# Two attention layers on Trainium2: the image weights of layer 1 kept whole in fp32, three probability buffers, and a new list of steps

### What is the reference?

```python
def layer(x, text, ip, Wq, Wk, Wv, Wk_ip, Wv_ip, Wout, bout):   # x: 32 x 112 x 320, context: 32 x 375 x 512
    q, k, v = heads(x @ Wq), heads(text @ Wk), heads(text @ Wv)
    out = softmax(q @ k.T / 4) @ v
    ip_k, ip_v = heads(ip @ Wk_ip), heads(ip @ Wv_ip)
    scores = q @ ip_k.T / 4
    # layer 0: text = context[:, :77], ip = the other 298 tokens; scores += 0.5 * sem, the result is scaled by a row factor
    # layer 1: text = context[:, :367], ip = the last 8 tokens; scores += mask of boxes
    out = out + softmax(scores) @ ip_v
    return out @ Wout + bout + x
```

### What was edited?

1. `k_ip1` and `v_ip1` are no longer split. They are loaded whole into `w_whole`, and ipk and ipv are four fp32 products each, where they were twelve fp32r products. The image tokens `ip_in` have a buffer of their own, and their own split (step "ip") is gone.
2. `w_hi` and `w_lo` hold six weights, not eight; `prob` has three buffers, not two, in the room.
3. Waits that came from shared room are gone or looser (`wo` waits for the sixth weight; the stacking of layer 1's queries, the masks and the first image keys no longer wait for ipv or the last split).
4. The list ORDER is new. Only its parts that matter are shown.

```diff
-PLACE = {"k_text0": 0, ..., "v_text1": 5, "k_ip1": 6, "v_ip1": 7}
+PLACE = {"k_text0": 0, "k_ip0": 1, "k_text1": 2, "v_ip0": 3, "v_text0": 4, "v_text1": 5}
+WHOLE = ("k_ip1", "v_ip1")
...
-        w_hi = sb("w_hi", [P, KD, len(WEIGHTS) * C], F32R)
-        w_lo = sb("w_lo", [P, KD, len(WEIGHTS) * C], F32R)
+        w_hi = sb("w_hi", [P, KD, len(PLACE) * C], F32R)
+        w_lo = sb("w_lo", [P, KD, len(PLACE) * C], F32R)
+        w_whole = sb("w_whole", [P, len(WHOLE), KD, C])
+        ip_in = sb("ip_in", [P, KD, B * IP1])
...
-        prob = sb("prob", [P, 2, NT * GROUP_W])
+        prob = sb("prob", [P, 3, NT * GROUP_W])
...
             if b == 0 and lay == 1:          # stack_q
-                queue.wait_ge(*freed(0, "ipv", 1))
...
                 if kind == "wo":
-                    sp.wait_ge(*split_done(len(WEIGHTS) - 1))
+                    sp.wait_ge(*split_done(len(PLACE) - 1))
...
-                elif kind == "load" and step[1] < len(LOADS):
-                    load_weight(step[1])
+                elif kind == "load":
+                    w = step[1]
+                    sp.dma_start(w_whole[:, w], weights[WHOLE[w]]).then_inc(whole_loaded[w], 16)
...
-                dst = prob[0:CT, n % 2, c * GROUP_W:(c + 1) * GROUP_W]
+                dst = prob[0:CT, n % 3, c * GROUP_W:(c + 1) * GROUP_W]
...
-                        act.wait_ge(pv_full, n - 1)
+                        act.wait_ge(pv_full, n - 2)
...
-                if c == 0 and n >= 2:        # sums, VectorE
-                    dve.wait_ge(pv_full, n - 1)
+                if c == 0 and n >= 3:
+                    dve.wait_ge(pv_full, n - 2)
...
                     if b == 0:               # "kip", GpSimd
                         pool.wait_ge(*freed(0, "ipkT", 1))
-                        pool.wait_ge(*split_done(len(WEIGHTS) - 1))
...
             def image_tokens(b, step, name):
-                weight_split(0, name)
-                pe.wait_ge(ip_lo_done, 1)
+                w = WHOLE.index(name)
+                pe.wait_ge(whole_loaded[w], 16)
+                pe.wait_ge(ip_loaded, 16)
                 t = claim(b, *step)
-                product(t[0:IPN, 0:C], [term for k in range(KD) for term in parts(
-                    ip_hi[:, k, :], ip_lo[:, k, :], weight(w_hi, name, k, a), weight(w_lo, name, k, a))])\
+                product(t[0:IPN, 0:C], [(ip_in[:, k, :], w_whole[:, w, k, :]) for k in range(KD)])\
                     .then_inc(full(b, *step), 1)
```

The list from its start to the first exponential, before and after ("0.ks.0.j" is on GpSimd's queue here, "0.weight.5" has a part on ScalarE and one on GpSimd):

```diff
-0.warm.0 0.ctx.0.0 0.weight.0 0.qs.0.0 0.ctx.0.1 0.ks.0.0 0.ks.0.1 0.ctx.0.2 0.weight.1 0.ks.0.3 0.weight.2 0.kt.0 0.gram.0 0.k.0.0 0.k.0.1 0.qs.0.2
-0.weight.3 0.q.0 0.k.0.2 0.masks.0 0.qs.0.1 0.weight.4 0.v.0.0 0.tp.0 0.mask.1 0.tpn.0 0.v.0.1 0.begin.v.0.2 0.tpT.0 0.max.0.0 0.max.0.1 0.qs.0.3
-0.v.0.2 0.sem.0 0.max.0.8 0.begin.v.0.3 0.load.13 0.semT.0 0.begin.k.1.0 0.ip.1 0.max.0.9 0.max.0.2 0.max.0.3 0.ks.0.2 0.begin.k.1.1 0.max.0.10
-0.weight.5 0.max.0.11 0.v.0.3 0.max.0.4 0.max.0.5 0.k.1.0 0.aux.1 0.max.0.6 0.max.0.7 0.k.1.1 0.max.0.16 0.load.12 0.max.0.17 0.begin.v.1.0 0.max.0.18
-0.aux.0 0.mT.0.0 0.weight.6 0.begin.v.1.1 0.max.0.19 0.load.14 0.load.15 0.max.0.12 1.next 0.max.0.13 0.v.1.0 0.max.0.14 0.ones.0 0.v.1.1 0.exp.0.0.0
+0.ctx.0.0 0.warm.0 0.ks.0.0 0.ctx.0.1 0.ks.0.1 0.weight.0 0.ctx.0.2 0.weight.1 0.kt.0 0.gram.0 0.weight.2 0.k.0.0 0.k.0.1 0.weight.3 0.q.0 0.k.0.2
+0.weight.4 0.v.0.0 0.qs.0.1 0.tp.0 0.v.0.1 0.tpT.0 0.weight.5 0.begin.v.0.2 0.begin.v.0.3 0.tpn.0 0.v.0.2 0.masks.0 0.qs.0.0 0.qs.0.2 0.sem.0
+0.max.0.0 0.v.0.3 0.mask.1 0.max.0.1 0.max.0.8 0.qs.0.3 0.max.0.9 0.begin.k.1.0 0.max.0.2 0.semT.0 0.max.0.3 0.max.0.10 0.begin.k.1.1 0.max.0.11
+0.max.0.4 0.max.0.5 0.k.1.0 0.max.0.6 0.max.0.7 0.k.1.1 0.begin.v.1.1 0.mT.0.0 0.max.0.16 0.max.0.17 0.begin.v.1.0 0.max.0.18 0.max.0.19 0.v.1.0
+0.load.0 0.max.0.12 0.ones.0 0.v.1.1 0.exp.0.0.0 0.max.0.13 0.exp.0.0.1 0.exp.0.0.2 0.max.0.14 0.max.0.15 0.v.1.2 0.exp.0.1.0 0.exp.0.1.1 0.pv.0.0
...
+1.next 0.mT.0.1 0.load.1 0.exp.0.1.2 0.ks.0.2 0.exp.0.2.0 0.ipk.1 0.exp.0.2.1 0.ks.0.3 0.wo.0 0.exp.0.2.2 0.wq.1 0.pv.0.1 0.exp.0.3.0 0.ks.1.0
...
```

More of the change, by code:

```diff
@@ L43 @@
 WEIGHTS = ["k_text0", "k_ip0", "k_text1", "v_ip0", "v_text0", "v_text1", "k_ip1", "v_ip1"]
-PLACE = {"k_text0": 0, "k_ip0": 1, "k_text1": 2, "v_ip0": 3, "v_text0": 4, "v_text1": 5, "k_ip1": 6, "v_ip1": 7}
+PLACE = {"k_text0": 0, "k_ip0": 1, "k_text1": 2, "v_ip0": 3, "v_text0": 4, "v_text1": 5}
+WHOLE = ("k_ip1", "v_ip1")
 ORDER = """
-0.warm.0 0.ctx.0.0 0.weight.0 0.qs.0.0 0.ctx.0.1 0.ks.0.0 0.ks.0.1 0.ctx.0.2 0.weight.1 0.ks.0.3 0.weight.2 0.kt.0 0.gram.0 0.k.0.0 0.k.0.1 0.qs.0.2
-0.weight.3 0.q.0 0.k.0.2 0.masks.0 0.qs.0.1 0.weight.4 0.v.0.0 0.tp.0 0.mask.1 0.tpn.0 0.v.0.1 0.begin.v.0.2 0.tpT.0 0.max.0.0 0.max.0.1 0.qs.0.3
@@ L54 @@
-0.v.0.2 0.sem.0 0.max.0.8 0.begin.v.0.3 0.load.13 0.semT.0 0.begin.k.1.0 0.ip.1 0.max.0.9 0.max.0.2 0.max.0.3 0.ks.0.2 0.begin.k.1.1 0.max.0.10
-0.weight.5 0.max.0.11 0.v.0.3 0.max.0.4 0.max.0.5 0.k.1.0 0.aux.1 0.max.0.6 0.max.0.7 0.k.1.1 0.max.0.16 0.load.12 0.max.0.17 0.begin.v.1.0 0.max.0.18
-0.aux.0 0.mT.0.0 0.weight.6 0.begin.v.1.1 0.max.0.19 0.load.14 0.load.15 0.max.0.12 1.next 0.max.0.13 0.v.1.0 0.max.0.14 0.ones.0 0.v.1.1 0.exp.0.0.0
-0.max.0.15 0.exp.0.0.1 0.exp.0.0.2 0.v.1.2 0.exp.0.1.0 0.mT.0.1 0.exp.0.1.1 0.weight.7 0.wo.0 0.pv.0.0 0.exp.0.1.2 0.exp.0.2.0 0.ipk.1 0.exp.0.2.1
@@ L58 @@
[L58 to L89, removed]
@@ L90 @@
-3.pv.1.2 3.exp.1.4.0 3.exp.1.4.1 3.exp.1.4.2 2.hsT.1 3.pv.1.3 3.qs.1.1 3.pv.1.4 3.oT.1.0 3.oT.1.1 3.oT.1.2 2.out.1 3.hsT.1 2.store.1 3.out.1 3.store.1
-2.fill.7.324 3.qs.1.3
+0.ctx.0.0 0.warm.0 0.ks.0.0 0.ctx.0.1 0.ks.0.1 0.weight.0 0.ctx.0.2 0.weight.1 0.kt.0 0.gram.0 0.weight.2 0.k.0.0 0.k.0.1 0.weight.3 0.q.0 0.k.0.2
+0.weight.4 0.v.0.0 0.qs.0.1 0.tp.0 0.v.0.1 0.tpT.0 0.weight.5 0.begin.v.0.2 0.begin.v.0.3 0.tpn.0 0.v.0.2 0.masks.0 0.qs.0.0 0.qs.0.2 0.sem.0
+0.max.0.0 0.v.0.3 0.mask.1 0.max.0.1 0.max.0.8 0.qs.0.3 0.max.0.9 0.begin.k.1.0 0.max.0.2 0.semT.0 0.max.0.3 0.max.0.10 0.begin.k.1.1 0.max.0.11
@@ new lines @@
+0.max.0.4 0.max.0.5 0.k.1.0 0.max.0.6 0.max.0.7 0.k.1.1 0.begin.v.1.1 0.mT.0.0 0.max.0.16 0.max.0.17 0.begin.v.1.0 0.max.0.18 0.max.0.19 0.v.1.0
+0.load.0 0.max.0.12 0.ones.0 0.v.1.1 0.exp.0.0.0 0.max.0.13 0.exp.0.0.1 0.exp.0.0.2 0.max.0.14 0.max.0.15 0.v.1.2 0.exp.0.1.0 0.exp.0.1.1 0.pv.0.0
+1.next 0.mT.0.1 0.load.1 0.exp.0.1.2 0.ks.0.2 0.exp.0.2.0 0.ipk.1 0.exp.0.2.1 0.ks.0.3 0.wo.0 0.exp.0.2.2 0.wq.1 0.pv.0.1 0.exp.0.3.0 0.ks.1.0
+0.exp.0.3.1 0.exp.0.3.2 0.pv.0.2 0.exp.0.4.0 0.exp.0.4.1 0.exp.0.4.2 0.residual.0 0.ks.1.1 0.pv.0.3 0.ipkT.1 0.masked 0.pv.0.4 0.aux.1 0.oT.0.0
@@ new lines @@
+0.aux.0 1.ctx.0.0 0.oT.0.1 1.ctx.0.1 0.oT.0.2 0.ipv.1 0.ks.1.2 1.ctx.0.2 1.kt.0 0.extra 0.hsT.0 1.v.0.0 0.out.0 1.q.0 0.xT.1 0.kip 1.k.0.0 0.qs.1.3
+0.q.1 1.k.0.1 0.ks.1.3 1.k.0.2 1.v.0.1 1.qs.0.0 1.tp.0 0.max.1.0 1.tpn.0 0.max.1.8 1.begin.v.0.2 1.gram.0 0.max.1.2 1.qs.0.3 0.max.1.10 1.v.0.2
+0.qs.1.1 1.tpT.0 0.max.1.4 1.begin.v.0.3 0.qs.1.0 0.max.1.6 1.v.0.3 0.max.1.16 1.sem.0 1.ks.0.3 0.max.1.18 0.qs.1.2 0.mT.1.0 1.qs.0.1 1.begin.k.1.0
+0.max.1.12 0.max.1.14 1.k.1.0 1.begin.k.1.1 0.mT.1.1 1.max.0.0 1.max.0.1 0.exp.1.0.0 1.k.1.1 0.exp.1.0.1 0.exp.1.0.2 1.max.0.8 1.qs.0.2 1.max.0.9
@@ new lines @@
+1.max.0.2 0.exp.1.1.0 0.exp.1.1.1 1.ks.0.0 0.exp.1.1.2 1.max.0.3 0.pv.1.0 1.max.0.10 0.exp.1.2.0 0.exp.1.2.1 1.max.0.11 0.exp.1.2.2 1.max.0.4
+1.max.0.5 1.ks.0.2 0.pv.1.1 1.max.0.6 0.exp.1.3.0 1.max.0.7 1.max.0.16 0.pv.1.2 1.mT.0.0 1.max.0.17 0.exp.1.3.1 0.exp.1.3.2 1.max.0.18 1.max.0.19
+1.ks.1.0 1.semT.0 0.exp.1.4.0 1.max.0.12 0.exp.1.4.1 1.max.0.13 0.exp.1.4.2 1.max.0.14 0.pv.1.3 1.max.0.15 1.exp.0.0.0 1.exp.0.0.1 0.pv.1.4 1.mT.0.1
+1.extra 1.exp.0.0.2 1.exp.0.1.0 0.oT.1.0 1.ks.1.3 1.exp.0.1.1 0.oT.1.1 1.ks.1.2 1.exp.0.1.2 1.v.1.0 1.exp.0.2.0 0.oT.1.2 2.next 1.pv.0.0 1.masked
@@ new lines @@
+1.pv.0.1 1.ks.1.1 1.exp.0.2.1 1.exp.0.2.2 1.exp.0.3.0 1.begin.v.1.1 0.hsT.1 1.exp.0.3.1 1.exp.0.3.2 1.v.1.1 1.exp.0.4.0 1.ks.0.1 1.exp.0.4.1
+1.exp.0.4.2 0.out.1 1.pv.0.2 1.kip 1.pv.0.3 0.store.1 1.pv.0.4 1.qs.1.1 2.qs.0.1 2.qs.0.2 1.oT.0.0 1.residual.0 2.qs.0.0 1.oT.0.1 1.oT.0.2 2.q.0
+1.hsT.0 1.v.1.2 2.ctx.0.0 2.ctx.0.1 1.out.0 2.ctx.0.2 2.kt.0 1.xT.1 2.k.0.0 1.q.1 2.k.0.1 2.k.0.2 2.v.0.0 2.tp.0 1.max.1.0 1.qs.1.3 1.max.1.8 2.tpn.0
+2.gram.0 2.ks.0.3 1.max.1.2 1.max.1.10 2.tpT.0 2.begin.v.0.1 2.sem.0 1.qs.1.0 1.max.1.4 1.max.1.6 2.ks.0.2 2.begin.k.1.0 1.max.1.16 2.v.0.1 1.max.1.18
@@ new lines @@
+2.begin.v.0.2 1.max.1.12 2.begin.k.1.1 1.qs.1.2 1.mT.1.0 2.ks.0.1 1.max.1.14 2.k.1.0 2.ks.0.0 2.v.0.2 1.mT.1.1 2.max.0.0 2.max.0.1 2.k.1.1 2.semT.0
+2.max.0.8 2.max.0.9 2.max.0.2 1.exp.1.0.0 2.begin.v.0.3 1.exp.1.0.1 2.max.0.3 2.v.0.3 2.max.0.10 1.exp.1.0.2 2.max.0.11 1.exp.1.1.0 2.max.0.4
+1.exp.1.1.1 2.max.0.5 1.pv.1.0 2.max.0.6 1.exp.1.1.2 1.exp.1.2.0 1.exp.1.2.1 2.qs.0.3 2.max.0.7 2.max.0.16 1.pv.1.1 1.exp.1.2.2 1.exp.1.3.0 2.max.0.17
```

(52 more changed lines are left out.)

### What did one profiled run look like?

The page is one execution under the profiler, slowest core; times in us unless marked ns, Lnnn a source line. Parts: engine busy times, 40 slices in busy tenths (PEclk is TensorE's granted clock), DMA queues, the critical chain, the costliest instruction groups (busy, mean ns, idle before and its releaser), DMA issues.

```text
span 288.4 us, 7296 instructions; the slowest of 8 cores (285.6 to 288.4 us)
## 1 busy us (share of the span) xinstructions
PE 275.2 (95%) x2858; PEld 244.0 (85%) x2858; DVE 185.5 (64%) x573; ACT 137.7 (48%) x311; POOL 60.6 (21%) x109
## 2 busy tenths in 40 slices
PE   7898898999999999999999999999999998889997
PEld 4697788778999889899999989898999977677875
DVE  2847488672448897854397868662689884118733
ACT  1545525862422676834323767652131385426650
POOL 0904644400166000000490000002470001040000
DMA  6995862458666106536571115213780003650001
GB/s 169 292 270 157 219 121 55 172 166 212 144 162 163 44 11 181 130 76 178 133 177 49 43 33 133 69 45 88 162 191 3 2 4 85 128 135 3 4 2 40
DMA packets 22052, 32.10 MB, mean 111 GB/s; under 512 B 5596, under 2 KB 17338, under 8 KB 22011
## 3 DMA queue, kind: packets, MB, share of 16 engines
q1 hardware_dynamic: 17442, 22.66, 29.5%
q0 software_dynamic: 3552, 7.83, 12.5%
...
## 4 chain that ended last, share of the span: by engine, by line
PE 78%; ACT 7%; DMA 7%; DVE 5%; issue 2%; POOL 0%; SPq 0%; DVEq 0%; ACTq 0%; POOLq 0%
PE ring_banks L1016 41%; PE outputs_pair L1169 10%; PE ring_banks L1130 8%; PE ring_banks L1146 8%; PE ring_banks L1026 6%; DMA prob<-in_w_v_ip_dram 4%; ACT prob L609 3%; DMA prob<-in_w_k_text_dram 3%; PE outputs_pair L1130 2%; PE ring_banks L1278 2%; DVE prob L819 1%; DVE k_lo L772 1%; PE ring_banks L1260 1%; ACT w_hi L538 1%; DMA q_st<-q_lo 1%
## 5 line engine op out<-in xcount | busy, mean ns | idle before, releaser
L1016 PE MATMUL ring_banks<-w_hi,ctx_hi 128*125 128x320 f32 (+1 forms) x128 | 41.8, 326 | 2.7 <-DVE w_lo L724 1.3
L1146 PE MATMUL ring_banks<-q_st,k_st 103*125 103x224 f32 x240 | 40.7, 286 | 0.3 <-DVE k_lo L772 0.2
L1130 PE MATMUL ring_banks<-k_st,q_st 96*112 96x376 f32 (+1 forms) x130 | 37.5, 357 | 2.3 <-issue 1.5
L1016 PE MATMUL ring_banks<-w_lo,ctx_hi 128*125 128x320 f32 (+1 forms) x128 | 39.6, 309 | 0.0
L1016 PE MATMUL ring_banks<-w_hi,ctx_lo 128*125 128x320 f32 (+1 forms) x128 | 39.5, 309 | 0.0
L1169 PE MATMUL outputs_pair<-prob,val 125*17 125x112 f32 x1280 | 37.3, 260 | 1.3 <-ACT prob L609 1.0
L819 DVE TENSOR_TENSOR prob<-ring_banks,semT 125x448 f32<-125x448 f32 x60 | 34.1, 617 | 6.5 <-PE ring_banks L1146 5.9
L1146 PEld LDWEIGHTS ring_banks<-q_st,k_st 103*125 103x125 f32 x240 | 33.9, 188 | 4.7 <-issue 3.1
L609 ACT ACTIVATE prob<-prob 125x448 f32<-125x448 f32 x60 | 32.5, 578 | 10.7 <-DVE prob L819 10.6
L807 DVE CUSTOM_DVE_ANT_0 ring_banks<-ring_banks,sem_f 112x298 f32<-112x298 f32 x80 | 37.3, 466 | 0.0
L615 ACT ACTIVATE prob<-ring_banks 125x448 f32<-125x448 f32 x60 | 29.7, 545 | 13.0 <-PE ring_banks L1146 9.9
...
## 6 DMA issues: line engine op xcount, KB each, us to landing
...
```

Source lines behind the costliest of these rows:

```text
L1016: last = nc.tensor.matmul(dst, *terms[t], start=(t == 0), stop=(t == n - 1))
L1130: last = nc.tensor.matmul(t[0:S, 0:TP], q_st[place][0:rows, p, r * S:r * S + S], k_st[place][0:rows, p, :], start=True, stop=True)
L1146: last = nc.tensor.matmul(t[0:CT, r * PAIR_W:r * PAIR_W + PAIR_W], k_st[place][0:K_EXP, p, c * CT:c * CT + CT], q_st[place][0:K_EXP, p, :] ...
```

### How long did it take before?

| what | before |
|---|---|
| median of 3 runs | 290.36 us |
| profiled execution, its own time | 290.2 us |
| its span (slowest core; cores 285.6 to 288.4 us) | 288.4 us |
| TensorE busy | 275.2 us (95%), 2858 matmul records |
| VectorE busy | 185.5 us (64%) |
| ScalarE busy | 137.7 us (48%) |
| GpSimd busy | 60.6 us (21%) |
| granted TensorE clock, every core | 1.00 |

### Did it help?

The edit cost 0.75% of the run time.

The change makes the kernel slower. In runs side by side it takes 292.92 us (median of 9, 291.69 to 294.53), the kernel before 290.66 us (median of 9); the ratio is 1.0075, with a 95% interval of 1.0052 to 1.0098.

What follows compares the result with a forecast made beforehand. TensorE was taken to bound the kernel, busy 139.16 of 140 us from 65 to 205 us. From 290.4 us, plus 1.0 and minus 3.0, with 1 us given back by the start, came 289.4 us, range 287.6 to 291.2 us.

Steps and rivals of the forecast that it cites:

- At most 0.8 us to win: 65 to 205 us: TensorE is busy 139.16 of 140 us, so buffer, waits and order can win at most 0.8 us.
- The image products cost 0.8 to 1.3 us more: Image products: eight fp32 products, up to 4.8 us, replace 24 fp32r ones of about 3.5 us; plus 0.8 to 1.3 us.
- About 1.5 us of the idle time between 45 and 65 us would go: 45 to 65 us: of TensorE's 1.7 us idle, 1.5 us was expected to go.
- about 1 us from 229 us on: From 229 us on: about 1 us of TensorE's idle time was expected to go; 229 to 245 us held 1.2 us.
- 0.5 us of the rest: Elsewhere in the kernel: half a microsecond of the remaining idle time was expected to go.
- The third probability buffer: Exponentials: could run one group further ahead; TensorE's waits for probabilities are 1.0 us in all.
- The way to slower: Start: layer 0's last key stackings behind the sixth split make maxima 2 to 3 us late; 291.6 us; slower overall 0.31.

### Why the kernel got slower, and where the prediction failed

The main cause is the place of one transfer. The new list issues the load of the last batch's context, 752 KB, at 179 us instead of 134 us, among the stackings of keys, and TensorE then stands still for 0.2 to 2.1 us at 183 to 188 us on seven of eight cores, in the midst of matmuls that wait for nothing. With only this load put back to its old place the kernel took 290.60 us (median of 9), 0.999 of the kernel before (0.9965 to 1.0014), where the whole change is at 1.0075 (1.0052 to 1.0098). With it put back and 960 KB that nothing uses loaded at the late place, it took 293.27 us (median of 9), 1.0073 (1.0037 to 1.0108). So it is the traffic there, and not what it carries. The place alone is not enough: with the same load issued at about 179 us in the old list the kernel took 291.05 us, 1.001 (0.9986 to 1.0034), and TensorE didn't stop.

What it holds up is, by the rows, TensorE's instructions. Without the load a block of the instruction queue (0.02 MB) passes 4.6 to 5.1 us before TensorE comes to this matmul, on every core. With it, on the slowest core, none passes from 176 to 184 us and one at 185.0 us, 0.7 us before TensorE comes there, with the DMA engines at a share of 1.1. On all seven cores that stop, TensorE goes on 2.4 to 2.9 us after the block, and the shorter before TensorE's arrival the block passes, the longer the stop; the core whose block came 3.1 us ahead doesn't stop. The Trainium skill ("Runtime: NRT & Kernel Launch", section "Instruction fetch mechanics") has each engine's instructions streamed in blocks of 16 KiB through a DMA queue of their own, and calls the cost mostly hidden. The trace agrees with the size of the block, 0.02 MB; that the cost is hidden holds for the kernel before, and not here, where it is up to 2.1 us. That TensorE waits for this block is inferred from that match on seven cores, and on five more with the unused load (2.5 to 3.0 us); no record names the wait, and what the 2.4 to 3.0 us between block and matmul are spent on stays open. Why the late load does no harm in the old list is argued only: its blocks come at most about 2 us late there.

The slowest core pays twice. On core 4 the granted clock fell from 1.00 to 0.50, the 1.2 GHz level, behind a stall of 2.13 us, and twelve matmuls took 3.03 us that take 1.77 us at full clock. Some core was below the full clock in 8 of 9 runs of the changed kernel and in 5 of 9 with the unused load, against 1 of 10 with the load put back and 1 of 24 of the kernel before. It also happened in 2 of 10 runs with the late load in the old list and in 3 of 10 with the new data in the old list, so the fall goes with the stall more often than without it, and isn't tied to it. The metric is the slowest of eight cores, and one of them nearly always had it: the slowest core lost 2.1 us, the median core 0.8 us. The Trainium skill ("TensorE: Matmul & The Clock Gate", section "What's actually happening") says that activity releases a throttle that is there by default. The trace agrees for this core, whose clock fell behind the stop and was back at 1.00 from 194 us on; but with the unused load a stall of 2.41 us left the clock at full speed, so a stall makes the fall possible and not certain.

The prediction was 289.4 us, 287.6 to 291.2 us, with slower at a chance of 0.31; 292.92 us was measured. Point by point:

- "At most 0.8 us to win" between 65 and 205 us, from TensorE's idle time there: right as a bound, and this is where it failed. It read a stretch that is 99% busy as one with little to win, and didn't ask what it had to lose. The new list moved a transfer of 752 KB by 45 us, outside the part of the list that is printed with the change as the part that matters, and no term of the sum and no rival was about it: its cost was put at nothing. The stretch lost 4.2 us of busy time on core 4 (138.82 to 134.58 us). 2.1 us of that is the stall; with the load put back it is 137.68 us, so about 1 us is the rest of the list's, and another 1 us isn't assigned. The clock's part comes on top, since a slow matmul counts as busy.
- The image products cost 0.8 to 1.3 us more: right, at the low end. They keep TensorE busy for 4.7 us and the split ones did for 3.8. The upper end set the busy time of the new ones against the start-to-start time of the old ones (3.5 us).
- About 1.5 us of the idle time between 45 and 65 us would go, about 1 us from 229 us on, and 0.5 us of the rest: the first two right in kind, the third wrong. TensorE's idle time fell from 1.7 to 0.6 us in the first and, on core 4, from 5.0 to 3.8 us between 229 us and the end (windows at fixed times, though the changed kernel is some us later there). But between 205 and 229 us it rose from 0.2 to 1.2 us, as TensorE waits for row maxima there. With the old list and the new data alone the first falls to 0.8 us, and the kernel stays at 1.000 (0.9978 to 1.0023): what the looser waits give, the fp32 products take.
- The third probability buffer would let exponentials run ahead: this brought nothing that can be measured. With the old list, TensorE waits 0.8 us for probabilities with two buffers and with three.
- The way to slower, stackings of keys behind the sixth weight's split, didn't come. They went out at 32.3 us, behind it, yet TensorE was busier in this stretch than before: on core 4 24.64 us of those from 20 to 45, against 22.36. The forecast took 1 us for it, and priced the whole way at 291.6 us without adding that up. So its chance for slower is no merit: the kernel got slower for a cause that the forecast didn't have.
- The sum without the late load is a ratio of 0.999, some 0.3 us less than before, with an interval that holds no change; 1.0 us less was forecast. The rest of the new list gives some back in smaller waits: 1.2 us at 99 us, which ends as a stacking of queries issued at 96.5 us lands (3.4 us later), 0.7 us for the residual rows, since the filling matmuls now come behind that wait instead of ahead of it, and the waits on row maxima behind 205 us. No run isolated these.
